# A new order of the first attention in a hybrid attention and MLP block on eight cores

**Trace summary.** The page is one execution under the profiler, slowest core; times in us unless marked ns, Lnnn a source line. Parts: engine busy times, 40 slices in busy tenths (PEclk is TensorE's granted clock), DMA queues, the critical chain, the costliest instruction groups (busy, mean ns, idle before and its releaser), DMA issues.

```text
span 99.7 us, 1621 instructions; the slowest of 8 cores (96.2 to 99.7 us)
## 1 busy us (share of the span) xinstructions
PE 89.1 (89%) x598; PEld 70.9 (71%) x598; DVE 61.5 (62%) x160; ACT 51.3 (51%) x107; POOL 29.7 (30%) x49
## 2 busy tenths in 40 slices
PE   5939999789999999999999899999999998699940
PEld 2213687465777878799887779998868963499930
DVE  5294268758685456699992845955821539646660
ACT  5313564557475275836999734674243280266400
POOL 6470006936930008543551730000460002100000
PEclk9995899999999999999999975999999999999999
DMA  0789989999930000007986060000000000000003
GB/s 13 179 142 299 247 194 306 331 302 283 352 123 1 7 0 3 0 0 182 238 210 164 1 158 0 0 0 7 0 0 0 0 0 0 0 0 7 0 0 105
DMA packets 6007, 9.61 MB, mean 96 GB/s; under 512 B 752, under 2 KB 4080, under 8 KB 6000
## 3 DMA queue, kind: packets, MB, share of 16 engines
q1 hardware_dynamic: 4992, 7.02, 25.2%
q0 software_dynamic: 864, 2.36, 9.6%
q10 hardware_dynamic: 144, 0.13, 0.4%
HBM read 6.88 MB, written 0.26 MB: 72 GB/s over the span
## 4 chain that ended last, share of the span: by engine, by line
PE 75%; DVE 11%; DMA 3%; ACT 3%; issue 2%; POOL 1%; DVEq 0%
PE bank L763 43%; PE bank L1079 5%; PE bank L952 4%; DMA x_in<-in_x 3%; PE bank L845 3%; PE bank L856 3%; PE bank L837 2%; PE bank L949 2%; PE bank L1143 2%; PE bank L774 2%; DVE m L547 1%; DVE bnst L621 1%; PE bank L826 1%; PE bank L832 1%; PE bank L1101 1%
## 5 line engine op out<-in xcount | busy, mean ns | idle before, releaser
L227 POOL TENSOR_TENSOR rstd<-mv,neg_half 128x1 f32<-128x1 f32 x8 | 5.3, 660 | 34.2 <-DVE mv L623 34.2
L697 DVE SCALAR_TENSOR_TENSOR probs<-bank,columns,probs 128x256 f32<-128x256 f32 x12 | 5.8, 484 | 6.6 <-ACT probs L442 5.6
L349 ACT ACTIVATE probs<-bank 128x512 f32<-128x512 f32 x12 | 6.9, 597 | 5.6 <-PE bank L845 4.0
L442 ACT ACTIVATE probs<-bank,columns 128x256 f32<-128x256 f32 x12 | 5.7, 475 | 7.3 <-PE bank L763 7.2
L547 DVE TENSOR_REDUCE m<-bank 128x2 f32<-128x512 f32 (+1 forms) x12 | 8.1, 690 | 1.6 <-PE bank L832 1.3
L769 PE MATMUL bank<-zeros_b 128*128 128x512 bf16 x22 | 7.6, 467 | 1.1 <-DVE zeros_b L476 1.1
L763 PE MATMUL bank<-wproj_raw,probs 128*128 128x256 f32 x32 | 7.2, 379 | 0.0
L763 PEld LDWEIGHTS bank<-wproj_raw,probs 128*128 128x128 f32 x32 | 5.9, 190 | 0.7
L845 PE MATMUL bank<-mid_lo,kst 128*128 128x256 f32 x24 | 5.6, 324 | 0.9 <-ACT mid_lo L343 0.8
L763 PE MATMUL bank<-in_hi,gate_8bit 128*128 128x256 f32 x24 | 5.4, 309 | 0.7 <-DVE in_hi L664 0.6
L243 POOL TENSOR_TENSOR wfc_lo<-wfc_raw,wfc_hi 128x512 fp32r<-128x512 f32 x4 | 5.0, 1268 | 1.9 <-ACT wfc_hi L339 1.9
(11 more groups left out here) (215 smaller groups left out, 236.7 us busy)
## 6 DMA issues: line engine op xcount, KB each, us to landing
wfc_raw<-in_wfc SPq DMA_DIRECT2D x1, 1024.0 KB, 8.6
wproj_raw<-in_wproj SPq DMA_DIRECT2D x1, 1024.0 KB, 18.4
gate_raw<-in_gate_w SPq DMA_DIRECT2D x1, 768.0 KB, 14.4
up_raw<-in_up_w SPq DMA_DIRECT2D x1, 768.0 KB, 16.0
down_raw<-in_down_w SPq DMA_DIRECT2D x1, 768.0 KB, 21.2
gate_raw<-gate_lift POOLq DMA_DIRECT2D x2, 384.0 KB, 3.5
up_raw<-up_lift POOLq DMA_DIRECT2D x2, 384.0 KB, 4.3
down_raw<-down_lift POOLq DMA_DIRECT2D x2, 384.0 KB, 3.8
```

The lines of the kernel that those rows point to most:

```text
L227: pool.tensor_tensor(dst, src, neg_half[:, 0:dst.shape[1]], ALU.pow).then_inc(E(ok), 1)
L349: act.activation(probs[t], banks[ST[t % 3]][:, :], ACT.Exp, scale=HD ** -0.5)\
L442: act.activation(silu[:, t, :], banks[pairs[t % 3][0]][:, 0:S], ACT.Silu, scale=col["gate_scale"][:, t:t + 1]).then_inc(E("silu"), 1)
L697: dve.scalar_tensor_tensor(out=full[:, t, :], in0=banks[pairs[t % 3][1]][:, 0:S], scalar=col["up_scale"][:, t:t + 1], in1=silu[:, t, :], o ...
```

**Old kernel.**

| | us |
|---|---|
| median of 3 runs (lowest, highest) | 100.45 (99.87, 101.12) |
| time of the profiled execution | 101.47 |
| its span, slowest core (core 5) | 99.7 |
| spans of the eight cores | 96.2 to 99.7 |
| TensorE busy, core 5 | 89.1 |
| VectorE busy | 61.5 |
| ScalarE busy | 51.3 |
| GpSimd busy | 29.7 |

**Computes.**

```python
x = x + attn_a(layernorm(x))   # a whole block of its own, below
x = x + ffn(layernorm(x))
x = x + attn_b(layernorm(x))
x = x + ffn(layernorm(x))      # the same weights as the first ffn

def attn_a(x):                 # 16 heads of 16 channels, one shared key and value head, causal
    h = ln(x, ln1_g, ln1_b)
    q = h @ wq + bq; k, v = split(h @ wkv + bkv)
    probs = softmax(causal(q k^T / 4))
    x = (probs @ v) @ wo + bo + x
    h = gelu(ln(x, ln2_g, ln2_b) @ wfc + bfc)        # 1024 wide
    return h @ wproj + bproj + x

def attn_b(x):                 # one head of 256 channels
    q, k, v = split(x @ w_qkv^T + b_qkv)
    return (softmax(q k^T / 16) @ v) @ w_out^T + b_out

def ffn(x):                    # 768 wide, weights rounded to 8 bits (float8_e4m3fn)
    return ((silu(x @ gate * gs) * (x @ up * us)) @ down) * ds
```

**Change tried.**

- SyncE issues both halves of `x`, before the other loads; ScalarE issues none.
- Zero matmuls at the start: 11, 2 and 3 where 10, 1 and 1 stood.
- All four `select` come first. ScalarE stacks sets 0 and 2, VectorE 1 and 3. Scores, turned maxima, `shifted` and `values` stand in a new order on TensorE. ScalarE copies six of the seven groups of turned maxima and `att_raw[0]`; VectorE goes through its twelve maxima without others between, and then takes the first step for the gate weights.
- GpSimd: the clears come before its two sums and `wfc_low(1)`; the third sum (`base2`) is gone.
- The end of the attention: the values of both halves come first; `turn_weights(0, 1)` and `turn_weights(1, 7)` stand between the turns of the results.
- `PROJ` is started with `xb` = `x` + `bproj`, and a copy by ScalarE of `wo`'s output (`cur1`, which is the sum with `base1`) is added by the identity; the second multiplication by `wo` and `base2` are gone. ScalarE loads the gelu table before it copies `cur1` and `bvo`.
- The query's constant of attention b is made by VectorE as a sum of products of `hn` with a row `key_bias`, which TensorE makes with the other bias products and ScalarE copies; `query_constant` is gone.

```diff
 # SyncE and ScalarE, loads
-            load("x0", x_in[:, 0, :], x[0, tokens(0), :])
+            for i in range(HALVES):
+                load(f"x{i}", x_in[:, i, :], x[0, tokens(i), :])
             load("columns", col_table[:, :], columns)
...
-            act.dma_start(x_in[:, 1, :], x[0, tokens(1), :]).then_inc(E("loaded_x1"), 16)
 # GpSimd
             wfc_low(0)
-            clear_later_keys(0)
-            clear_later_keys(1)
+            for t in (0, 1, 2, 3, 5, 7):
+                clear_later_keys(t)
+            pool.wait_ge(E("y"), 1)
+            pool.wait_ge(E("loaded_rows"), 16)
+            pool.tensor_tensor(base1[:, :, :], y[:, :, :], row["bo"].unsqueeze(1).broadcast_to([P, HALVES, H]),
+                               ALU.add).then_inc(E("base1"), 1)
+            pool.tensor_tensor(xb[:, :, :], x_in[:, :, :], row["bproj"].unsqueeze(1).broadcast_to([P, HALVES, H]),
+                               ALU.add).then_inc(E("xb"), 1)
             wfc_low(1)
-            clear_later_keys(2)
-            clear_later_keys(3)
-            pool.wait_ge(E("base2_begun"), 1)
-            pool.wait_ge(E("base1"), 1)
-            pool.tensor_tensor(base2[:, :, :], base2[:, :, :], base1[:, :, :], ALU.add).then_inc(E("base2"), 1)
-            clear_later_keys(5)
-            clear_later_keys(7)
 # ScalarE
+            stack(0, 0)
+            stack(2, 2)
             round_fc(0)
             maxima(0, 0, 2, 0)
+            maxima(1, 2, 2, 0)
             exps(0)
-            maxima(1, 2, 2, 0)
+            maxima(2, 4, 4, 0)
             exps(1)
-            maxima(2, 4, 4, 0)
-            exps(2)
-            round_fc(1)
-            exps(3, 4, 5, 6, 7, 8, 9, 10, 11)
+            maxima(3, 0, 2, 1)
+            exps(2, 3)
+            maxima(4, 2, 2, 1)
+            exps(4, 5, 6)
+            maxima(5, 4, 2, 1)
+            exps(7)
+            act.wait_ge(E("pv"), 1)
+            act.activation(att_raw[0][:, :], banks[7][:, :], ACT.Copy).then_inc(E("raw0"), 1)
+            exps(8, 9, 10, 11)
...
+            round_fc(1)
             turned_weights(0, 1)
-            turned_weights(1, 2)
             round_fc(2)
+            turned_weights(1, 7)
             round_fc(3)
-            act.wait_ge(E("bvo_made"), 1)
-            act.activation(bvo[:, :], banks[7][:, 0:H], ACT.Copy).then_inc(E("bvo"), 1)
             act.activation(scratch[:, :], ident[:, 0:1], ACT.Gelu_apprx_tanh)
...
+            act.wait_ge(E("hn_0"), 2)
+            keep1(0)
             act.wait_ge(E("T_0"), 2)
...
+            act.wait_ge(E("hn_1"), 2)
+            keep1(1)
+            act.wait_ge(E("bvo_made"), 1)
+            act.activation(bvo[:, :], banks[0][:, 0:H], ACT.Copy).then_inc(E("bvo"), 1)
 # VectorE
-            for s in range(2, 7):
+            for s in range(2, 12):
                 maxima(s)
-            turned_maxima(3, 0)
...
+            lifted("gate", 0)
+            turned_maxima(6, 6)
...
+            dve.wait_ge(E("key_bias"), 1)
+            for i in range(HALVES):
+                dve.scalar_tensor_tensor(out=products[:, i, :], in0=hn[:, i, :], scalar=1.0, in1=key_bias[:, :],
+                                         op0=ALU.mult, op1=ALU.mult, accum_out=of_token[:, i:i + 1])\
+                    .then_inc(E("of_token"), 1)
+            dve.wait_ge(E("of_token"), HALVES)
+            dve.tensor_scalar(constant[:, :], of_token[:, :], shift[:, KT:], None, ALU.add).then_inc(E("constant"), 1)
 # TensorE: the new order in full from the first scores to the end of the attention, waits left out
+            select(0..3); scores(0, 1, 2); turn of v; turn_maxima(0, 0, 2); scores(3); scores(4)
+            turn_maxima(0, 2, 2); scores(5); shifted(0); scores(6); turn_maxima(0, 4, 4); scores(7); shifted(1)
+            scores(8); turn_maxima(1, 0, 2); shifted(2); scores(9); shifted(3); turn_maxima(1, 2, 2); scores(10)
+            shifted(4); scores(11); shifted(5); turn_maxima(1, 4, 2); shifted(6); shifted(7); values(0..3)
+            shifted(8); turn_maxima(1, 6, 2); shifted(9); turn of att_raw[0]; shifted(10); shifted(11)
+            values(4..7); values(8..11); turn of attn[0]; turn_weights(0, 1); turns of att_raw[1] (2 and 2)
+            turn_weights(1, 7); residual(0, base1); head_output; turn of attn[1]; head_output; ...
+            pe.wait_ge(E("xb"), 1)
+            pe.wait_ge(E("wqk"), 1)
+            for i in range(HALVES):
+                residual(PROJ[i], xb, i, True)
+            pe.wait_ge(E("cur1"), 1)
+            residual(PROJ[0], cur1, 0, False)
+            pe.wait_ge(E("wqk"), 2)
+            pe.wait_ge(E("hn_0"), 2)
+            turn(7, hn[:, 0, :]).then_inc(E("T_0"), 1)
...
+            pe.wait_ge(E("hn_1"), 2)
             turn_apart(2, 6, hn[:, 1, :]).then_inc(E("T_1"), 1)
-            residual(1, PROJ[1], base2)
-            for k in range(KT):
-                head_output(1, PROJ[1], k, last=False)
...
             for c in range(2):
                 fc_low(c)
+            pe.wait_ge(E("cur1"), 2)
+            residual(PROJ[1], cur1, 1, False)
+            pe.wait_ge(E("bvo"), 1)
...
+            accumulate([(banks[6][:, H:2 * H], b[:, KT + k:KT + k + 1].broadcast_to([P, P]), wqk[:, k, :])
+                        for k in range(KT)])
             for t in range(KT):
                 accumulate([(banks[6][:, t:t + 1], wqk[:, KT + k, tile(t)], b[:, k:k + 1]) for k in range(KT)])
-                accumulate([(banks[6][:, KT + t:KT + t + 1], wqk[:, k, tile(t)], b[:, KT + k:KT + k + 1]) for k in range(KT)])
...
-            query_constant(0)
-            query_constant(1)
```

More of the change, by code:

```diff
@@ L866, in _ @@
             scores(0)
-            select(3, 5)
             scores(1)
+            scores(2)
             for j in range(HALVES):
@@ L912, in _ @@
             ins.then_inc(E("pv"), 1)
[L913 to L921 removed]
+            pe.wait_ge(E("m_act"), 6)
             pe.wait_ge(E("exp"), 6)
@@ L938, in _ @@
             ins.then_inc(E("pv"), 1)
[L939 to L940 removed]
+            for t in range(8, 12):
+                pe.wait_ge(E("exp"), t + 1)
+                ins = values(t, 7)
+            ins.then_inc(E("pv"), 1)
             pe.wait_ge(E("attn"), 1)
             turn(5, attn[:, 0, :]).then_inc(E("ts0"), 1)
[L943 to L952 removed]
             def turn_weights(r, o):
@@ L995, in _ @@
-            pe.wait_ge(E("base2"), 1)
-            residual(0, PROJ[0], base2)
-            for k in range(KT):
-                head_output(0, PROJ[0], k, last=False)
-            pe.wait_ge(E("hn_0"), 2)
-            pe.wait_ge(E("bvo"), 1)
-            turn(7, hn[:, 0, :]).then_inc(E("T_0"), 1)
-            pe.wait_ge(E("wqk"), 2)
             pe.wait_ge(E("hn_1"), 2)
             turn_apart(2, 6, hn[:, 1, :]).then_inc(E("T_1"), 1)
-            residual(1, PROJ[1], base2)
-            for k in range(KT):
-                head_output(1, PROJ[1], k, last=False)
```

213 lines of the change are left out of this document (94 added, 119 removed).

**Effect.** New time over old: 0.962, so faster.

| | before | after |
|---|---|---|
| median of 4 runs, us (lowest, highest) | 100.78 (99.87, 101.36) | 96.87 (96.69, 97.11) |
| ratio, 95% interval | | 0.962 (0.954 to 0.970) |
| time of the profiled execution | 101.47 | 96.69 |
| its spans, slowest and quickest core | 99.7, 96.2 | 94.5, 91.7 |
| TensorE, VectorE, ScalarE, GpSimd busy | 89.1, 61.5, 51.3, 29.7 | 85.9, 60.7, 53.5, 29.0 |

A forecast was written before the change was run, and what follows sets the result against it. TensorE's instruction stream was taken as the bound, with holes in the first attention and clock falls on the slowest core. From the median 100.45, -2.5 for the path and -0.65 for the clock gave 97.3 us, range 95.8 to 98.9.

The forecast's parts named there:

- the first attention: New order closes TensorE's holes: 15.0 us of its work, second wo sum 2.6 earlier, lower bound 1.2.
- the walk: First attention's new order followed through its waits to the fc: no hole above 0.1, 0.35 set aside for narrow waits.
- the price of `cur1`: End of first attention: chain from wo sum at 34.7 to 38.85, fc 2.5 earlier; 0.9 of TensorE saved off the path.
- the second residual: The second cur1 residual, inside the fc, adds 0.43.
- the second attention: Two query constants of 0.59 each go; ScalarE's exponentials then bound; 0.75 gained at output product, multiply-sums covered.
- warm matmuls: Four zero matmuls added at the start; with the full-width key bias, slowest core loses about one clock fall, -0.65 on median.
- the full-width product: Key bias puts 0.87 of full columns where one-column passes stood, before the second clock fall, making that stretch denser.
- both falls kept: Rival: slowest core keeps both clock falls, at start and gate products; 97.95, with late warms 98.3; chance 0.19.
- ScalarE becomes the bound: Rival, first attention: maxima copies wait behind exponentials, half the holes return, +1.2, 98.5; chance 0.14.
- the other side: Rival, first attention: five ScalarE copies hold in-order TensorE, 0.98 of hole each, 4.9 us, 102.9; chance 0.05.
- No fall on any core: Rival: no clock fall at start or gate products, another 2.2 saved, 95.8; chance 0.07.
- The load of x: Start: x's second half issued 0.43 later, hidden; other loads 0.43 to 0.47 later, up to +0.5 waiting for wq.

The follow-up runs named there:

- second_product: Changed kernel without cur1: GpSimd adds base1 into xb and TensorE multiplies by wo a second time for the residual, as in the old kernel; 95.38 us, ratio 0.953.
- dense_wait: Changed kernel with bvo product before layer-norm turns, cur1 residuals inside fc, later cur1 copy, full-width key-bias product amid one-column ones, two zero matmuls behind; 94.58 us, 0.945.
- after_again: The changed kernel run once more with no edit, as reference; 96.44 us, ratio 0.962.
- before_again: The kernel before the change run once more, for its clocks; 99.98 us, ratio 0.998.

**Why the prediction was right, and where its steps missed.**

**Right in mechanism, short by 0.5: the first attention.** The holes behind turned maxima went, and the walk's claim that no wait opens a new one held: busy 14.12 of 14.12. Mis-sized was the term "15.0 of TensorE's work", which measured 14.12. Two of its parts were too long: the turned maxima took 1.27 start to start, not 1.8, and the values 2.9, not 3.2. So "2.6 earlier" at the second `wo` sum was 3.27. What that term also never priced is which engine copies: it called the 2.6 holes and pacing, while ScalarE as the copier is worth 0.6 to 0.9 and the order 3.1 to 3.4, both in front of the new end. What that end is worth by itself no run shows.

**Right: the price of `cur1`.** 4.15 was walked from the `wo` sum to the fc, 4.31 came. The mark set for "wrong", a wait for `cur1` over 0.6, was crossed with 0.72 and said nothing: the walk itself holds 35.6 to 36.4, a wait of 0.8. A mark must be worked out from the same sum that it is to test. What the prediction left out is that saving the 0.9 of TensorE work "not on the path" costs more by its wait than it brings, 0.58 against 0.25, which second_product shows, and that the 1.35 up to `hn_0` stand in front of the copy by ScalarE's list and not by its data.

**Right: the second residual.** +0.43 forecast, +0.36 measured; the projection's gate products come 2.66 earlier after the selection, where 2.1 was given, the difference being the first term.

**Short by 0.2: the second attention.** -0.75 forecast, -0.98 measured, twice. The chain to the first exponential gained 0.68, about the one constant in front of it. The turn of `pb(0)` gained 1.05 and the output product 0.99. Before, the turn started 0.5 behind the end of the first exponential, because the second constant and the value product stood in front of it on TensorE; after, it starts 0.15 behind it. The term let ScalarE's exponentials bound both, and before the change TensorE's queue did. The multiply-sums are covered, as said, though one took twice its price (below).

**Not shown: warm matmuls.** The -0.65 of the clock was argued for both places. At the start the fall was absent in every later profiled execution, with the old warm count as well. The step read two falls in one execution as what the slowest core of before usually has; by the means of the clocks it had two falls in 17 of 55 executions, and those took a median of 100.5 us, 0.6 more than the others. That is far less than one fall off every execution, and whether the warm matmuls had a part in it is open. The Trainium skill, "TensorE: Matmul & The Clock Gate", section "What's actually happening", says that the number of matmuls at the lower clock varies from run to run of one kernel; by this case's rows that agrees, two cores of eight fell at the start in one execution of before and none in the next.

**Right in cause, not in count: the full-width product.** "Where one-column passes stood" falls are fewer, 19 of 24 against 25 of 80, and taking the product out brings them all back. But the slowest core of after still had its fall; a fall on one core of eight sets the time, as the rival "both falls kept" argued. That rival named two falls, though, and no core of after's ten executions has a mean clock near 0.965, as two falls give. That the second fall "agrees" with what the prediction takes there from the Trainium skill ("TensorE: Matmul & The Clock Gate", section "Why this matters for your kernels") is weaker than it reads: ahead of it TensorE stood idle for 0.45 on core 5 of before, and for 0.48 on core 3 of after, which had no fall. What differs is what TensorE did before that wait.

**The sum.** -2.5 - 0.65 was forecast. The path gave -3.64, the medians -3.91 (100.78 to 96.87); over the 55 and ten executions they are 100.30 and 96.58, which is -3.72. Where the forecast had -2.5 for the attention and its end, they gave -3.0; the 0.35 set aside for narrow waits in the attention was not needed; and the clock's -0.65 has 0.1 to 0.3 for it. So it was luck that 97.3 came near 96.9: two errors lean against each other, a gain of the path that was put 1.1 too small and a gain of the clock that is mostly not there.

**The rivals.** "ScalarE becomes the bound" and "the other side" asked for holes behind `m_act`; there were none. "No fall on any core" did not come true in after, but dense_wait is its picture.

**The load of x.** The bound of +0.5 for a wait for wq was not touched. "Hidden" holds on the cores whose second half landed in 2.0 to 2.4, not on the three of after where it took 3.7 to 3.9 and which started last. The first half lands 0.4 to 1 us sooner when it is alone (2.1 against 2.5 to 3.1), and the time shows neither: 96.46 against 96.44. By the rule of the Trainium skill weighed there ("DMA: Bandwidth & Descriptors", section "Issuing engines are not separate DMA queues") the move would give the first half nothing; there the landing times decide otherwise.

**What to carry to other kernels.**

On an engine that works in order, a product that is saved is worth nothing if the copy that replaces it has to be waited for; put the copy where its own data are there, and the wait behind everything that doesn't need it. Price an order and the choice of who copies apart, and take every slot of a walk from a row: the 0.14 a pair of the earlier trace rows gives 1.1 for the turned maxima that the walk put at 1.8. A clock fall that one execution shows should be looked for in others before it is priced, and the list of mean clocks has it for executions that were not profiled. Where one-column products stand ahead of a wait, full-width work among them is worth a try: here the falls behind them became fewer.

**What the hardware showed that was not expected.**

- The second multiply-sum took 0.93 where the first, of the same shape, took 0.43. GpSimd's timeline on core 1 of after has its own sum of two operands just then:

```profile
69.19 1.59 POOL L289 TENSOR_TENSOR base<-cur,bvo 128x256 f32<-128x256 f32 x2 [0.62 <-DVE hn L630]
```

The 0.93 is the same on cores 0, 3 and 5. The Trainium skill, "SBUF — State Buffer", section "Who interferes with whom", says that VectorE and GpSimd share one pair of ports and that the later one is blocked; the extra 0.50 would fit that, and no run here moved GpSimd's sum to prove it.
- The first half of x landed in 2.0 to 2.2 us when the second was issued 0.43 behind it by the same engine, and in 2.4 to 3.4 with the second issued beside it by another; both are of 128 KB. The second half paid for it on some cores, 3.2 to 3.9.
- Whether a core's clock falls at the gate products differs between cores and executions of one kernel (two and four cores of eight in after and after_again). Its price is 9.71 to 9.75 against 8.21 in all 25 falls behind the full-width product, and 0.9 to 1.5 in those of before and before_again.
